# A second attention layer rewritten tile by tile, with its first batch's front moved into the feed-forward layer

## Time and profile before

| | us |
|---|---|
| kernel, median of 3 runs | 1109.04 (1108.37 to 1109.69) |
| profiled execution | 1109.23, span 1107.4 |
| TensorE products busy | 817.5 (74%) |
| VectorE busy | 662.8 (60%) |
| last product of the feed-forward layer (L740) starts | 234.46 |
| first turn of the attention's rows (L209) starts | 242.98 |
| first scores (L1069) start | 254.23 |
| last residual add of the attention (L1216) | 391.80 to 392.28 |

### The profile page before, as it was taken

One profiled execution on the slowest core, in us unless ns is written; L12 is line 12 of the kernel. 1 busy time (PEld: TensorE's weight loads), 2 busy tenths in 40 slices (PEclk: granted clock), 3 DMA queues, 4 the chain that ended last, 5 costly groups with the idle time before them and its releaser, 6 DMA issues.

```text
span 1107.4 us, 15356 instructions
## 1 busy us (share of the span) xinstructions
PE 817.5 (74%) x5378; PEld 565.9 (51%) x5378; DVE 662.8 (60%) x1758; ACT 380.0 (34%) x923; POOL 309.2 (28%) x375
## 2 busy tenths in 40 slices
PE   7998899977988839776788798898875443256570
PEld 5675455556776728664455454554442122245560
DVE  2563776644666664344659789798867886722221
ACT  2342334330111202210566666677744331111110
POOL 1401000002221106326232333142221222047763
PEclk9799999997998859996889899999985565568885
DMA  9300000000000065973100000000009200224446
GB/s 338 107 1 1 0 1 1 1 1 1 1 1 1 29 204 184 293 233 125 47 1 10 1 2 11 2 1 1 2 2 422 86 1 0 76 65 78 81 78 142
DMA packets 30856, 72.87 MB, mean 66 GB/s; under 512 B 6806, under 2 KB 17751, under 8 KB 29404
## 3 DMA queue, kind: packets, MB, share of 16 engines
q1 hardware_dynamic: 22332, 56.67, 14.4%
q0 software_dynamic: 8448, 15.21, 7.0%
HBM read 57.69 MB, written 14.17 MB: 65 GB/s over the span
## 4 chain that ended last, share of the span: by engine, by line
PE 47%; DVE 23%; issue 15%; POOL 6%; ACT 6%; DMA 4%; SPq 0%; DVEq 0%; POOLq 0%; ACTq 0%
PE psum L1370 5%; DVE attn_region L2046 4%; PE psum L1820 3%; PE psum L709 3%; PE psum L1088 3%; PE psum L1863 2%; PE psum L1060 2%; PE psum L1846 2%; PE psum L1069 2%; POOL scratch L1768 2%; PE psum L1379 2%; PE psum L1072 2%; PE psum L740 2%; PE psum L362 2%; ACT attn_region L1974 1%
## 5 line engine op out<-in xcount | busy, mean ns | idle before, releaser
L1974 ACT ACTIVATE attn_region<-attn_region 128x256 f32<-128x256 f32 x256 | 126.8, 497 | 35.3 <-DVE attn_region L2051 35.1
L1863 PE MATMUL psum<-ident,attn_region 128*128 128x128 f32 x640 | 107.7, 293 | 19.4 <-DVE scratch L2064 12.1
L2046 DVE CUSTOM_DVE_ANT_0 attn_region<-psum,attn_region 128x256 f32<-128x256 f32 x256 | 93.0, 419 | 36.6 <-PE psum L1846 30.9
L1863 PEld LDWEIGHTS psum<-ident,attn_region 128*128 128x128 f32 x640 | 69.8, 145 | 73.5 <-issue 60.6
L1420 DVE SCALAR_TENSOR_TENSOR scratch<-scratch,psum 128x256 f32<-128x256 f32 x36 | 15.2, 422 | 128.1 <-ACT scratch L1407 128.1
L201 POOL TENSOR_TENSOR ln_rstd<-ln_mv,minus_half 128x2 f32<-128x2 f32 x20 | 14.3, 715 | 249.6 <-DVE ln_mv L185 249.5
L709 PE MATMUL psum<-ffn_region,xT 128*128 128x512 f32 x128 | 61.8, 621 | 0.0
L2064 DVE COPY scratch<-psum 128x512 f32<-128x512 f32 x80 | 55.0, 688 | 8.1 <-PE psum L1863 7.6
L2773 POOL DMA_INDIRECT l_sums<-ffn_region,scratch x32 | 50.6, 1581 | 25.7 <-DVE ffn_region L2898 17.5
L1768 POOL TENSOR_TENSOR scratch<-attn_region 128x512 f32<-128x512 f32 x16 | 20.4, 1272 | 132.9 <-ACT attn_region L1977 131.7
L1884 PE MATMUL psum<-scratch,attn_region 128*32 128x128 f32 x1024 | 55.5, 289 | 0.9 <-ACT scratch L1990 0.9
(11 more groups left out here) (381 smaller groups left out, 1892.3 us busy)
## 6 DMA issues: line engine op xcount, KB each, us to landing
ffn_region<-in_f_experts_dram SPq DMA_DIRECT2D x33, 384.0 KB, 4.7
attn_region<-in_f_experts_dram SPq DMA_DIRECT2D x4, 3072.0 KB, 20.9
l_expert_rows<-prob SPq DMA_DIRECT2D x16, 256.0 KB, 4.5
ffn_region<-in_f_w_dram SPq DMA_DIRECT2D x1, 2048.0 KB, 11.3
attn_region<-in_l_wo_dram SPq DMA_DIRECT2D x1, 2048.0 KB, 19.6
attn_region<-in_l_w_dram SPq DMA_DIRECT2D x1, 1536.0 KB, 6.3
ffn_region<-in_f_gate_dram SPq DMA_DIRECT2D x1, 1408.0 KB, 6.2
attn_region<-in_l_w_dram SPq DMA_DIRECT2D x4, 256.0 KB, 4.6
```

The costliest lines, as they stand in the source:

```text
L1863: ins = pe.transpose(l2_pt_ps[n % 2][:, t * P:(t + 1) * P], l2_prob[:, u % 2, t, g * P:(g + 1) * P], ident[:, :])
L1974: ins = act.activation(ps, ps, ACT.Exp, bias=l2_neg[:, u % 2, r, g:g + 1], accum_out=l2_sum[:, j, h:h + 1])
L2046: st.mark(dve.tensor_tensor_reduce(out=l2_prob[:, u % 2, g, r * S:(r + 1) * S], in0=l2_sc[g][:, r * S:(r + 1) * S], in1=l2_mask[:, b % 2, ...
```

```diff
@@ helpers @@
+        def turn_batch(pe, turns, src, turn=turn):
...
@@ l0_ffn_gpsimd @@
+            for b in range(2):
+                ln_gpsimd(pool, LN_A[b])
...
@@ l0_ffn_tensor @@
+            def turn_first_queries():
+                pe.wait_ge(s_ln_norm, LN_A[0] + 1)
+                pe.wait_ge(s_hid, NT + 1)
+                turn_batch(pe, turns, xn, bank(4).rearrange("p (c s) -> p c s", c=C))
+                assert turns.now() == TURNS_A[0]
...
+                else:
+                    l1_compress(pe, 0)
...
+                elif t + 1 < NT:
+                    turn_first_queries()
+                else:
+                    l1_rotary(pe, 0, 0)
...
@@ l0_ffn_scalar @@
+                if t == NT - 1:
+                    l1_compressed(act, 0)
...
+                if t == NT - 2:
+                    turn_evac(act, turns, xT, bank(4))
...
@@ l0_ffn_vector @@
+                    if t == NT - 2:
+                        l1_normalise(dve, st, 0)
...
+                    l1_normalise(dve, st, 1)
...
@@ l1 tiles @@
+        l1_prob = [prob[:, :], ffn_region.tensor[:, 0:H1 * SK]]
...
@@ l1_attn_gpsimd @@
+            rotated(0)
+            rotated(1)
+            for n in range(NT):
+                i = n // TB
+                if n + 2 < NT:
+                    rotated(n + 2)
+                if n % TB:
+                    ln_gpsimd(pool, LN_F[i])
+                elif i + 2 < B:
...
@@ l1 helpers @@
+        qc_ps = [bank(3 if b == 0 else 0)[0:QC1, 0:S] for b in range(B)]
+
+        def l1_compress(pe, b):
+            pe.wait_ge(s_turn_out, TURNS_A[b])
+            for c in range(C):
+                ins = pe.matmul(qc_ps[b], l1_dq[:, c, :], xT[:, c, :], start=(c == 0), stop=(c == C - 1))
+            ins.then_inc(s_qc, 1)
+
+        def l1_compressed(act, b):
+            act.wait_ge(s_qc, b + 1)
+            act.activation(qcT, qc_ps[b], ACT.Copy).then_inc(s_qc_out, 1)
+
+        def l1_rotary(pe, n, k):
+
+            j = n % TB
+            if k == 0:
+                pe.wait_ge(s_qc_out, n // TB + 1)
+            pe.wait_ge(s_qrot, 4 * n + k + 1)
+            if n == 0 and k == 1:
+                pe.wait_ge(s_vals_out, H1 // 2)
+            for a in range(2):
+                for e in range(2):
+                    h = 2 * (2 * k + e)
+                    ins = pe.matmul(qr_ps[k % 2][:, (2 * a + e) * P:(2 * a + e + 1) * P], l1_qr[:, a, h * R1:(h + 2) * R1],
+                                    qcT[:, j * P:(j + 1) * P], start=True, stop=True)
+            ins.then_inc(s_qr, 1)
+
+        def l1_normalise(dve, st, b):
+            ln_vector(dve, st, b, LN_A[b])
+            ln_apply(dve, b, TURNS_A[b - 1] if b else 17)
...
@@ l1_attn_tensor, turn @@
+                if b == 1:
+                    pe.wait_ge(s_res, 2 * NT + 1)
+                else:
+                    pe.wait_ge(s_qc_out, b)
...
@@ l1_attn_tensor @@
+            def rotary(n, ks):
+                if n < NT:
+                    for k in ks:
+                        l1_rotary(pe, n, k)
+
+            rotary(0, (1, 2, 3))
+            turn(1)
+            rotary(1, (0, 1))
+            scores(0)
+            rotary(1, (2, 3))
+            for n in range(NT):
+                i = n // TB
+                if n + 1 < NT:
+                    scores(n + 1)
+                if n % TB == 0:
+                    if i + 1 < B:
+                        l1_compress(pe, i + 1)
+                    turn_probs(n)
+                    rotary(n + 2, range(4))
+                    if i:
+                        pe.wait_ge(s_qc_out, min(i + 2, B))
+                        turn_rows(i - 1)
+                else:
+                    rotary(n + 2, (0, 1))
+                    if i + 2 < B:
+                        turn(i + 2)
+                    turn_probs(n)
+                    rotary(n + 2, (2, 3))
+                    if i:
+                        pe.wait_ge(s_res, n + 2 * NT + 1)
+                        logits(i - 1)
+                weigh(n)
...
@@ l1_attn_scalar @@
+            exponential(0)
+            for n in range(NT):
+                i = n // TB
+                if n % TB == 0 and i + 1 < B:
+                    l1_compressed(act, i + 1)
+                if n % TB and i + 2 < B:
+                    turn_evac(act, turns, xT)
+                turned_out(n)
+                if n + 1 < NT:
+                    exponential(n + 1)
+                if n % TB == 0 and i:
+                    rows_turned(i - 1)
...
@@ l1_attn_vector @@
+            def mask(n):
+                dve.wait_ge(s_score, n + NT + 2)
+                dve.wait_ge(s_ptT, n + NT)
+                dve.tensor_tensor(heads(l1_prob[n % 2]), heads(sc1_ps),
+                                  unseen[:, n:n + 1, :].to_broadcast([P, H1, SK]), ALU.add).then_inc(s_masked, 1)
...
             for k in range(4):
+                multiply(0, k)
+            for k in range(2):
+                multiply(1, k)
+            mask(0)
+            maxima(0)
+            subtract(0)
+            for k in range(2, 4):
+                multiply(1, k)
+            divide(0)
+            for n in range(NT):
+                i = n // TB
+                if n + 1 < NT:
+                    mask(n + 1)
+                    if n % TB:
+                        multiply(n + 2, 0)
+                    maxima(n + 1)
+                    if n % TB:
+                        multiply(n + 2, 1)
+                    subtract(n + 1)
+                    for k in range(2 if n % TB else 0, 4):
+                        multiply(n + 2, k)
+                    divide(n + 1)
+                add(n)
+                if n % TB:
+                    dve.wait_ge(s_res, 2 * NT + n + 2)
+                    ln_moments(dve, st, i)
+                    rows_scaled(i)
+                elif i + 2 < B:
+                    l1_normalise(dve, st, i + 2)
...
```

More of the change, by code:

```diff
@@ L202, in ln_gpsimd @@
                                ALU.pow).then_inc(s_ln_rstd, 1)
-        def turn_batch(pe, turns, src):
+        def turn_batch(pe, turns, src, turn=turn):
             pe.wait_ge(s_turn_out, turns.now())
@@ L212, in turn_batch, with turn_evac @@
             turns.k += 1
-        def turn_evac(act, turns, dst):
+        def turn_evac(act, turns, dst, ps=bank(0)):
             act.wait_ge(s_turned, turns.now() + 1)
-            act.activation(flat(dst[:, :, :]), bank(0), ACT.Copy).then_inc(s_turn_out, 1)
+            act.activation(flat(dst[:, :, :]), ps, ACT.Copy).then_inc(s_turn_out, 1)
             turns.k += 1
@@ L627, in flamingo @@
         l1_wo = attn_region.take([P, H1, D])
+        qcT = attn_region.take([QC1, S])
         kv_h = scratch.take([P, 4, 2, CT])
@@ L952, in flamingo @@
         scratch.restart()
+        qrT = scratch.take([P, H1 // 2, S])
+        qrot = scratch.take([P, 2, 2, 2 * P])
         xn_all1 = scratch.take([P, NT, D])
         xT_all1 = scratch.take([P, C, T])
-        qcT = scratch.take([QC1, S])
-        qrot = scratch.take([P, 2, 2, 2 * P])
-        qrT = scratch.take([P, H1 // 2, S])
+        l1_prob = [prob[:, :], ffn_region.tensor[:, 0:H1 * SK]]
         scratch.at = scratch.tensor.shape[1] - F1_WORDS
@@ L991, in l1_attn_gpsimd, with rotated @@
                 pool.sem_inc(signal, start)
-            def rotated(i, j):
-                pool.wait_ge(s_score, i * TB + (NT + j))
+            def rotated(n):
+                j = n % TB
+                pool.wait_ge(s_score, n + NT)
                 for k in range(4):
-                    pool.wait_ge(s_qrot, i * 8 + (4 * j + k + 3))
+                    pool.wait_ge(s_qrot, 4 * n + k + 3)
                     pool.tensor_tensor(qrT[:, 2 * k:2 * k + 2, j * P:(j + 1) * P],
@@ L999, in rotated @@
                                        qrot[:, k % 2, 1, :].rearrange("p (a q) -> p a q", a=2), ALU.add).then_inc(s_qrT, 1)
[L1001 to L1012, removed]
+            rotated(0)
[7 more added lines that the diff above has]
+                elif i + 2 < B:
+                    ln_gpsimd(pool, LN_A[i + 2])
         sc1_ps = bank(1, 2)
@@ L1016, in flamingo @@
         qr_ps = [bank(5), bank(6)]
-        qc_ps = bank(0)[0:QC1, 0:S]
+        qc_ps = [bank(3 if b == 0 else 0)[0:QC1, 0:S] for b in range(B)]
[8 more added lines that the diff above has]
+        def l1_rotary(pe, n, k):
+            j = n % TB
+            if k == 0:
[12 more added lines that the diff above has]
+            ln_apply(dve, b, TURNS_A[b - 1] if b else 17)
         def l1_attn_tensor(pe, turns):
[L1020 to L1023, removed]
             def turn(b):
                 pe.wait_ge(s_ln_norm, LN_A[b] + 1)
+                if b == 1:
+                    pe.wait_ge(s_res, 2 * NT + 1)
+                else:
+                    pe.wait_ge(s_qc_out, b)
                 turn_batch(pe, turns, xn)
@@ L1044, in logits @@
                 ins.then_inc(s_logit, 1)
[L1046 to L1071, removed]
+            def scores(n):
+                i, j = n // TB, n % TB
```

(132 more changed lines are left out.)

## The result

The changed kernel took 1073.67 us (median of 4 runs, 1067.29 to 1077.20) against 1108.70 us for the one before: ratio 0.9687, 95% interval 0.9631 to 0.9743, that is 28 to 41 us less. A second set of runs gave 1075.47 against 1106.30 us, ratio 0.9720 (0.9637 to 0.9802). The forecast was 1081 us.

The account below looks back on a forecast made before the run. TensorE was taken to bound the rewritten attention: 109 + 3 + 4 + 4 + 3 + 1.5 = 124.5 us in place of 152.6, 28 us saved, so 1109 - 28 = 1081 us, range 1072 to 1092 us.

Parts of the forecast that it names:

- The idle time: Rewritten attention: TensorE waits that stay, about 4 us over the steady steps, 4 at the last tile, some 3 at the front.
- One buffer made the order wait: Old attention: single buffer blamed for TensorE waits of 2.95 us (next batch's rows), 1.58 (rotated queries), 2.57 (last division).
- The clock's term: Rewritten attention: TensorE, hardly idling, holds nearly the full clock; 3% of 109, or 3 us, allowed for loss.
- the work: Rewritten attention: TensorE's busy time multiplied by granted clock, about 109 us at full clock, was to stay.
- The layer norm's delay of the feed-forward layer: Feed-forward layer: the layer norm put into its tile 6 delays that layer by about 1.5 us.
- What came after: Router and experts, behind the rewritten attention: start earlier and take as long as before.
- The rival: Whole attention: clock stays at 0.75, 158 us with idle, kernel near 1114 us; slower by over 0.2% given chance 0.02.

## Why the prediction came out right, and where its reasons did not

The forecast was 1081 us, 28 us saved, range 1072 to 1092. Measured were 1073.67 us and, in a second set, 1075.47 us, so 35 and 31 us saved. In the rewritten stretch itself the two profiles differ by 31.6 us.

**The main cause.** TensorE bounds the attention, and the new order of work on TensorE and VectorE keeps it fed: its idle time in the stretch fell from 25.1 to 11.4 us. The order is what counts. With two buffers in the old loops the kernel took 1103.32 us, as before (ratio 0.9998, 0.9952 to 1.0043); with the new loops and the old single buffer it took 1075.33 us, once VectorE did the rotary multiplies early. Which part of the new order does it (scores one tile ahead, rotary products two ahead, the next batch's rows turned earlier) was not taken apart.

**The clock gave back 12.3 us more, of which the change can claim about 8.** The granted clock rose from 0.89 to 0.96 over the steps (from the first tile's residual add to the last tile's), worth 7.1 us, and from 0.76 to 0.90 at the front. That it goes with fewer waits is borne out by two runs with one buffer in which TensorE had the same list of instructions: 17.1 us idle in the steps at a clock of 0.90, and with VectorE's multiplies early 5.2 us idle at 0.98. At the front some 4 us are not the change's: the same old front code ran at 0.76 in one profile and at 0.87 in another, 43.1 and 38.6 us long with 9.1 us of idle time in both.

**The idle time was forecast nearly right in sum, and that was partly luck.** It was set at 4 us in the steady steps, 4 at the last tile and 3 at the front, 11 in sum against 11.4 measured. They lay elsewhere: about 6.3 us at the front, 2.4 in the steady steps, 2.7 at the end. The front's is mostly one wait of 4.13 us: the second tile's last rotary multiplies stand on VectorE behind the first tile's mask, maximum and subtraction. The kernel before had the same block there, with waits of 2.65 and 1.59 us; the change put two of that tile's four multiplies ahead of the mask and left two behind.

**"One buffer made the order wait" was the step that failed.** The forecast put three waits down to the single buffer: 2.95 us for the next batch's rows, 1.58 us for rotated queries, 2.57 us for the last division. With two buffers in the old loops they stood as before, at up to 2.9, 1.6 and 2.7 us. Putting one buffer back into the new loops did cost nearly everything (1102.26 us, steps 105.2 in place of 85.7 us). But with one buffer and the rotary multiplies moved ahead of the maximum and subtraction on VectorE, the kernel took 1075.33 us and the steps 83.3 us. So the second buffer is not what the softmax needs. The buffer lets the mask start when the scores end; without it the mask waits for the turn of the tile before, and in VectorE's queue the multiplies that TensorE needs wait behind it: 16.2 us of TensorE's time over front and steps, 13.5 of them in the steps, and 0.4 after the move. In the steps of the old loops TensorE waited only 0.6 us for these multiplies; moving them alone was not tried there. With one buffer in the new loops, the multiplies started 3.65 us after a mask that they don't depend on (304.81 and 301.16 us). The Trainium skill's page "PSUM — Partial Sum Buffer", section "Engine vs sequencer instructions", says that the queues of ScalarE, VectorE and GpSimd are strict FIFO; these traces agree.

**The clock's term was 3 us too small, the work 5 us too large, and the two partly cancelled.** 3 us of loss were allowed of the 109 us of work; 6.2 us remained, since the clock still falls at the front (0.85 over 22.7 us, behind the 4.13 us wait) and at the end (0.90). The work itself was set at 109 us and came to 104.0, about 5 us less: 1.6 us of it, the first turn and compression, had moved into the feed-forward layer, which the sum forgot; where the rest went is open, and busy time multiplied by a mean clock is a coarse measure. The sum was 124.5 us; measured were 122.0 us for the stretch and 0.7 us in the feed-forward layer.

**The layer norm's delay of the feed-forward layer** was set at 1.5 us. The vector work of the last feed-forward tile did start 1.3 us later, but half of that was regained by the layer's end: 0.7 us net.

**What came after** was said to take as long as before: 715.1 us before, 712.9 and 716.4 us in the two profiles after.

**The rival**, that the clock would stay at 0.75 all through, did not happen: it was 1.00 over 56 us in a row, in which TensorE had only two waits, of 1.1 and 1.0 us. TensorE's two levels are 1.2 and 2.4 GHz; at the lower one the last tile's 16 value products took 6.56 us before (6.72 after), at the higher one another tile's 16 took 3.70. Over the steps the clock was 0.89 where TensorE was 86% busy and 0.96 where it was 94% busy. The Trainium skill's "TensorE: Matmul & The Clock Gate", section "What's actually happening", says that the gate goes by how busy the engine has been lately; the traces agree in direction.

**The front moved into the feed-forward layer earned about 3 us.** With the rewritten loops but the front behind the layer the kernel took 1081.86 us, 6.4 us more than the whole change, a difference not clear of the spread; in the profiles the first scores came 12.7 us behind the layer's last add in place of 9.9. So of the 31.6 us some 3 are the moved front's, about 3 are clock ahead of the first scores, 1.2 lie between the first scores and the first tile's add, and 24.3 are the steps', where some 4 us are the third tile's rotary products, now issued ahead of that add.

What stays open: the new order was tested as one piece, and the clock of the front differs from profile to profile, so that the 31.6 us, from a single profile of before, may be some 4 us too high for the change alone. The whole kernel's difference, 28 to 41 us by its interval, is no finer.

## What to carry to other kernels

Where two engines hand work to each other, look in the waiting engine's list for what it waits for, and then at what stands ahead of that in the other engine's queue: in the new loops with one buffer the costly wait was for a 0.69 us multiply stuck behind a mask with a condition of its own. Issue first what the bounding engine needs to go on, then what can wait; a second buffer is one way to take the block out of the queue, another order does it without the memory. A second buffer in an order that runs dry elsewhere gave nothing clear of the noise, as the old loops showed. A gain in a bounding TensorE's waits may bring more from its clock: here 10.8 us less idle time in the steps came with 7.1 us less lost to the clock.

## What the runs showed of the hardware that was not expected

- The same code ahead of the change ran at a granted clock of 0.76, 0.88 or 0.94 between 27 and 56 us in different profiles, and layer 0's attention ended anywhere from 87.5 to 96.8 us. A span difference between two single profiles can hold 8.8 us that no edit made.
- Stretches at the lower clock occurred though no wait in the steps was longer than 3.0 us: with one buffer, rotary products behind a wait of 2.71 us took 3.31 us for 16 in place of 2.05, at 84% busy over the steps (88.10 of 105.20 us) and a mean clock of 0.90.
- Between 15 and 20 us the profile of before has a clock of 1.00 while four products took 2.08 us, which took 1.13 us in the profile of after. Near the start of the program the durations told more than the clock column.
